# Output stage of a macaron block: gate tiles loaded from ScalarE's queue instead of the sync engine's

## The diff under test

Gate tiles 2 to 15 are no longer loaded by the sync engine. ScalarE issues the load of tile t + 2 right behind its fourth split of tile t; that split has waited for GpSimd's fourth product of tile t, which frees the buffer. The loads of tiles 0 and 1 stay where they were. The waits of the sync engine on `gated` go away with its loads.

```diff
+        def load_gate(eng, t):
+            eng.dma_start(gate[t % 2][:], gate_dram[t, :, :, :]).then_inc(gate_loaded[t % 2], 16)
+
         @block.sync
         def _(sp):
-            def load_gate(t):
-                sp.dma_start(gate[t % 2][:], gate_dram[t, :, :, :]).then_inc(gate_loaded[t % 2], 16)
-
             def load_x(n):
                 sp.dma_start(x[:, n % XS, :], src[n // KT, :, n % KT, :]).then_inc(x_loaded[n % XS], 16)
...
-            load_gate(1)
+            load_gate(sp, 1)
             for n in range(KT, XS):
                 load_x(n)
             sp.wait_ge(w_split, 2)
             for n in range(KT):
                 load_x(n)
-            sp.wait_ge(gated, KT)
-            load_gate(2)
             for n in range(KT * NT):
-                if n % KT == 0 and n // KT + 3 < NT:
-                    sp.wait_ge(gated, n + 2 * KT)
-                    load_gate(n // KT + 3)
                 sp.wait_ge(added, n + 1)
                 sp.dma_start(dst[n // KT, :, n % KT, :], x[:, n % XS, :]).then_inc(stored[n % XS], 16)
...
                 nc.scalar.activation(high[t % 2][:, g, :], o_tile(t)[:, g, :], ACT.Copy).then_inc(high_ready, 1)
+                if g == KT - 1 and t + 2 < NT:
+                    load_gate(act, t + 2)
```

## The computation

```python
g = outs.reshape(B, S, h, d)
mu = jnp.mean(g, axis=(1, 3), keepdims=True)
var = jnp.mean(jnp.square(g), axis=(1, 3), keepdims=True) - jnp.square(mu)
g = (g - mu) * jax.lax.rsqrt(var + GN_EPS)
y = g.reshape(B, S, N_HIDDEN) * gn_scale + gn_bias
return out_gate * y @ Wo + bo        # the caller adds x
```

## Baseline

| | us |
|---|---|
| time before, median of 3 (lowest to highest) | 3391.86 (3388.17 to 3393.80) |
| the profiled execution's own time | 3392.48 |
| its span in the profile | 3390.5 |
| output phase, about | 2561 to 2791 in the span |
| busy in those 230 us: PE / DVE / ACT / POOL | 190.33 / 167.85 / 83.80 / 93.24 |

### One profiled run, no edit

How to read it: one execution, slowest core, us unless ns; L and a number is a source line. 1 busy time by engine, 2 the same in 40 slices (tenths; PEclk the granted TensorE clock), 3 DMA queues, 4 the chain that set the end, 5 groups by cost and what they waited for, 6 DMA issues and landing times. The chain is left out here.

```text
span 3390.5 us, 189736 instructions
## 1 busy us (share of the span) xinstructions
PE 3186.6 (94%) x83236; PEld 2718.0 (80%) x83236; DVE 2794.9 (82%) x4862; ACT 1537.9 (45%) x2316; POOL 1296.8 (38%) x1195
## 2 busy tenths in 40 slices
PE   7999999799999999958999999999996987999999
PEld 5888888577776777748999999999995765888887
DVE  7787877889898988957999999999997857777875
ACT  4555554577767676741221122112213324555554
POOL 1232232200000000006887888888774421232322
PEclk9999999899999999988999999999997998999999
DMA  2222121333232333246777777777765773122221
GB/s 112 87 80 106 74 111 64 124 101 104 91 115 82 112 91 102 79 131 155 201 200 199 199 200 200 200 201 200 199 184 170 224 219 122 74 96 89 78 108 62
DMA packets 486566, 453.05 MB, mean 134 GB/s; under 512 B 55504, under 2 KB 448848, under 8 KB 467280
## 3 DMA queue, kind: packets, MB, share of 16 engines
q1 hardware_dynamic: 483632, 449.50, 43.9%
q10 hardware_dynamic: 2848, 2.56, 0.3%
HBM read 331.33 MB, written 120.60 MB: 133 GB/s over the span
## 5 line engine op out<-in xcount | busy, mean ns | idle before, releaser
L861 DVE SCALAR_TENSOR_TENSOR ain_conv<-ain_padded,ain_taps,ain_conv 128x512 f32<-128x512 f32 x576 | 447.8, 777 | 20.4
L381 POOL TENSOR_TENSOR ffn_out<-ffn_gate,ffn_xres 128x512 f32<-128x512 f32 x128 | 164.4, 1317 | 757.4 <-DVE ffn_gate L285 757.1
L1562 ACT ACTIVATE rec_u<-rec_ps_end 128x256 f32<-128x256 f32 x128 | 49.2, 384 | 631.7 <-PE rec_ps_end L1614 631.7
L942 POOL TENSOR_TENSOR ain_half<-ain_sq 128x1024 f32<-128x1024 f32 x15 | 41.6, 2775 | 700.9 <-ACT ain_sq L959 700.9
L1330 POOL TENSOR_TENSOR rec_d_norm<-rec_dmat,rec_early 128x512 f32<-128x512 f32 x128 | 162.8, 1272 | 173.8 <-DVE rec_dmat L1412 173.8
L46 PE MATMUL ffn_ring<-ffn_mixrh,ffn_wrh 128*128 128x512 f32 x512 | 202.0, 395 | 10.9 <-DVE ffn_mixrl L337 10.9
L46 PE MATMUL ffn_ring<-ffn_mixkh,ffn_wkh 128*128 128x512 f32 x512 | 205.8, 402 | 6.5 <-DVE ffn_mixkl L211 6.5
L46 PE MATMUL ffn_ring<-ffn_mixkh,ffn_wkl 128*128 128x512 f32 x512 | 203.2, 397 | 0.0
L46 PE MATMUL ffn_ring<-ffn_mixrh,ffn_wrl 128*128 128x512 f32 x512 | 203.2, 397 | 0.0
L46 PE MATMUL ffn_ring<-ffn_mixrl,ffn_wrh 128*128 128x512 f32 x512 | 202.5, 395 | 0.0
L46 PE MATMUL ffn_ring<-ffn_act_h,ffn_wvh 128*128 128x512 f32 x512 | 201.7, 394 | 0.0
(11 more groups left out here) (255 smaller groups left out, 9878.8 us busy)
## 6 DMA issues: line engine op xcount, KB each, us to landing
rec_early<-coeffs SPq DMA_DIRECT2D x512, 128.0 KB, 3.0
streams<-ain_buf SPq DMA_DIRECT2D x48, 1024.0 KB, 5.1
rec_qkv<-streams SPq DMA_DIRECT2D x126, 384.0 KB, 3.4
rec_qk_pe<-streams SPq DMA_DIRECT2D x127, 256.0 KB, 3.4
rec_late<-coeffs SPq DMA_DIRECT2D x504, 64.0 KB, 2.3
ffn_xres<-in_x SPq DMA_DIRECT2D x16, 1024.0 KB, 6.6
ffn_x<-x SPq DMA_DIRECT2D x16, 1024.0 KB, 8.3
gate<-ain_gate SPq DMA_DIRECT2D x16, 1024.0 KB, 3.9
```

Source lines behind the costliest of these rows:

```text
L381: added = nc.gpsimd.tensor_tensor(out[:, m, :], gate[:, m, :], xres[:, m, :], ALU.add)
L861: nc.vector.scalar_tensor_tensor(out=out[:], in0=pad[:, n:n + TOK], scalar=taps[:, u // KT, u % KT, n:n + 1], in1=out[:], op0=ALU.mult, op ...
L942: nc.gpsimd.tensor_tensor(half2[:], sq[:, 0:2, :], sq[:, 2:4, :], ALU.add).then_inc(halved2, 1)
L1562: nc.scalar.activation(u[:], ps_end[:, :, 1, :], ACT.Copy).then_inc(u_ready, 1)
```

## Timing with the edit

About level: a run takes 0.33% less time than it did.

The changed kernel takes 3383.30 us (median of 8 runs, 3377.53 to 3387.32) against 3393.25 us before in the same comparison. The ratio is 0.9967, with a 95% interval of 0.9957 to 0.9976: faster by 0.33%, some 11 us (8 to 15). The forecast was 3380 us. One of the eight executions before took 4689.25 us, some 1290 us more than any other, and is left out of the ratio. The profiled execution's span fell from 3390.5 to 3381.5 us. The last matmul of the output phase starts at 2779.78 us instead of 2790.26, and its first one at 2580.4 instead of 2580.7, so all of the difference lies in that phase.

The account below looks back on a forecast made before the run. The prediction took the output phase as held by TensorE and VectorE in turn, with 20.2 us lost through late x reloads behind gate loads; 12 us won gave 3391.9 - 12 = 3380 us, range 3371 to 3390.

Parts of the forecast that it names:

- What bounds the phase: Output phase, 2657 to 2770 us: TensorE loses 20.2 us, 16.1 waiting for low halves, as VectorE waits 29.3 us for x.
- Why reloads are late: Sync engine's queue: the 1 MB gate load stands ahead of a store, so the next reload is issued over 9 us later.
- GpSimd's wait for gates is off the path: Output phase: GpSimd waits for gates too, but ScalarE's splits wait 33.4 us for TensorE and not for GpSimd.
- When the loads are issued: ScalarE's queue: gate loads issued behind the fourth split, 6 to 12 us earlier than before for most tiles.
- The sum: Whole kernel: 12 of the 20.2 us lost are won, 3391.9 - 12 = 3380 us.
- What keeps the rest: Output phase: the rest of the 20.2 us stays lost to x reloads that still come late and VectorE's own order.
- The way to the slower side: Output phase: gate load from another queue delays x transfers, nine tiles lose 1 us more each, 3401 us; slower 0.06.

## Looking back

### Why the prediction held, and where a step of it was off

The main cause, stated outright: the sync engine's loop has only two stores of x under way and waits for them in order, and in each tile the stores behind the 1 MB gate load in its queue took up to 9.6 us to land: 12 of the 29 stores between 2657 and 2755 us took over 8 us. The loop stood still for them, reloads of x came late, VectorE's `finish` waited, the next tile's low halves came late and TensorE idled. Gate loads in ScalarE's queue leave that queue to the x transfers: 1 store of 32 took over 8 us, and the kernel took 0.9967 of the time. That the place counts and not the time is shown by the loads issued from ScalarE at their old time, 0.9967 too. That the loop's wait is the link is borne out by the kernel with three stores under way instead of two and the gate loads where they had been before the change: it took 3375.15 us against 3396.57 (ratio 0.9936). There the stores landed sooner as well (7.1 us at most), so what the third store gives by itself is open.

- **What bounds the phase.** The prediction said that TensorE loses about 20 us after 2657 us, mostly in waits for low halves, because VectorE waits for reloaded x. Right. Without the gate loads TensorE was busy all 113 us of that stretch and the kernel was faster by 0.6% (0.5 to 0.7), about 20 us. The size was a little low: the prediction compared with the 0.233 us a matmul took from 2600 to 2657 us, and that stretch holds 10 us at a granted clock of 0.75. At the 0.225 us of a run with no gaps the 399 matmuls take some 90 us, and the loss is 23.
- **Why reloads are late.** The prediction laid it on the gate load standing ahead of stores in one queue. Right, by two runs that part queue and time. With the loads one tile earlier in the same queue nothing was gained (ratio 1.000, 0.9989 to 1.001); with the loads in ScalarE's queue at a later time the whole gain came (0.9967, 0.9956 to 0.9978).
- **GpSimd's wait for gates is off the path.** Right. The change took its wait for gates from 67.1 to 5.9 us in that stretch. But letting GpSimd go early by itself, all loads as before, gave 0.999 (0.998 to 1.0001), at most two thousandths, and with the loads late in ScalarE's queue GpSimd waited 53.8 us again and the gain stayed.
- **When the loads are issued.** The prediction took them as issued after the fourth split, 6 to 12 us earlier than before. They are issued about when the first of the four splits starts: 11.3 us earlier for tile 8 (2646.11 instead of 2657.43 us), 12.8 for tile 9, 22.5 for tile 15 (2731.50 instead of 2753.97), in part because the phase itself runs faster. The term was too small, and it had no weight: loads one tile earlier in the old queue gained nothing, and loads from ScalarE at about the old time gained all.
- **The sum.** 12 us of 20 were forecast, and 11 (8 to 15) came. That it would be 12 of 20 was a judgement and not worked out from a row, so the closeness is in part luck. TensorE's extra matmuls in the same 113 us bear out the 11: 443 instead of 399, and 44 at the 0.225 us that one takes in the run with no gaps (113.0 / 503) are 9.9 us.
- **What keeps the rest.** The prediction named two things: x reloads that still come late, and VectorE's own order. The first is right, the second is not. After the change VectorE still waits 25.7 us for x, and the sync engine 66.2 of 98 us for stores. With one store more under way the whole loss went, though VectorE's order was left alone: between 2657 and 2770 us VectorE no longer waited for x, and TensorE had no gap. Nor were the shared DMA engines short: in that run they were 79% busy, against 77% after the change and 74% before.
- **The way to the slower side** was that the gate load would hold up the x transfers at a worse moment. It does hold them up: stores land in 5.1 us at the median and 9.1 at most after the change, against 3.6 and 5.3 with no gate loads. But before it was 7.0 and 9.6, so it is no worse.

The Trainium skill, DMA: Bandwidth & Descriptors, section "Queues, rings and completion order", states that each DMA engine takes turns between the queues that have work, packet by packet. That fits what is seen: a store beside the gate load in another queue is mostly held up less than one behind it (over 8 us in 1 of 32 stores, against 12 of 29). The same page of the Trainium skill, section "Issuing engines are not separate DMA queues", says that starting DMAs from several engines saves only the time to issue them. Here 0.33% came from such a split, and it is no case of more bandwidth: four pieces in the one queue gave 0.9954 (0.9941 to 0.9968), with 247 GB/s between 2657 and 2770 us against 246 after the change. What paid was the order of the bytes.

### What to carry to other kernels

Where one queue carries large loads and small transfers that the program waits for in order, look at how long the loop stands still behind each large one, not at the share of busy DMA. Look also at how many of the small ones the loop keeps under way: here one more was worth 0.64% and splitting the large load 0.46%, against 0.33% for a second queue (the last two have intervals that overlap). To learn whether the place or the time of a load matters, move each alone.

### What the hardware showed beyond what was expected

VectorE's operations on 4 elements take 0.16 us by themselves and up to 1.2 us while GpSimd multiplies. In the kernel before, GpSimd had products running from 2679.95 to 2685.39 us, and VectorE's timeline reads (start, length):

```profile
2683.16 1.03 DVE L1830 TENSOR_TENSOR aout_m<-aout_head 128x4 f32<-128x4 f32 x1
2684.23 1.18 DVE L1832 TENSOR_TENSOR aout_var<-aout_head,aout_m 128x4 f32<-128x4 f32 x1
2685.44 0.17 DVE L1834 TENSOR_SCALAR aout_var<-aout_var 128x4 f32<-128x4 f32 x1
```

The third starts as the products end and is fast. In the kernel with late loads from ScalarE the same operation fell into the products and took 1.21 us. Their length in the products is nearly that of one product (1.3 us), which fits what the Trainium skill, SBUF — State Buffer, section "Who interferes with whom", says of VectorE instructions with two inputs in SBUF: they contend with a GpSimd instruction that reads SBUF, and one of them blocks the other. The operation of 1.21 us has a single tensor as input and so is no case of that sentence; the traces show only that it is slow in the same place. The 10.8 us that the change spared VectorE this way had little price: sparing them alone, with all loads as before, gave 0.999 (0.998 to 1.0001), and VectorE then waited 30.4 us for x between 2657 and 2770 us.

TensorE's idle gaps went with more lost time than their length. In the stretch from 2657 to 2770 us a matmul took 0.243 us on average before (96.89 / 399, granted clock 0.95), and 0.225 us with three stores under way (granted clock 1.00, the 2.4 GHz level). These are some 7 us on 399 matmuls, beside the 16.1 us of idle time. The clock fell in three places. In windows of 2 us it is 0.50 (the 1.2 GHz level) from 2688 to 2690 us, 0.54 from 2714 to 2716 and 0.50 from 2756 to 2758, each time just after TensorE had waited for a low half, for 4.1, 2.0 and 2.2 us. Behind the six other waits of that stretch, of 0.6 to 1.8 us, it stayed at 1.00. Not every wait of 2 us brings the fall: with the late loads from ScalarE's queue one of 2.1 us ended at 2699.27 us, and the clock stayed at 1.00.
